# Handing v over by pairs of rows, and taking the LayerNorm sums in halves

### What does this kernel compute?

```python
zn = layer_norm(z, gamma_z, beta_z)                     # z: (1, 384, 384, 128)
w = softmax(einsum('bqkz,zh->bhqk', zn, w_z) + b_z + INF * (mask - 1), -1)   # 8 heads
mn = layer_norm(_gn(x), gamma_m, beta_m)                # over the 64 channels
v = (mn @ w_v + b_v).reshape(B, S, N, H, C)             # S = 512, N = 384, H * C = 256
o = einsum('bhqk,bskhc->bsqhc', w, v)
g = sigmoid(mn @ w_g + b_g).reshape(B, S, N, H, C)
out = x + (o * g).reshape(B, S, N, H * C) @ w_o + b_o
```

### What was edited?

The projection of v stands 7 rows ahead (V_ODD) and, for its third piece, 6 (V_EVEN), where it stood 9 and 8. average waits for the pair of rows that it needs, every second row, where it waited for a group of 8. v_hi checks at every pair that the buffer is free. project takes the transposed rows' check at its first two pieces (the second piece shares its PSUM bank with the transposes). The sum and the sum of squares of the LayerNorm are each taken in two halves of 12 values; the first half of the sum stands one step earlier than the whole sum stood, and the second half of the sum of squares one step later.

```diff
--- before.py
+++ after.py
@@ -45,6 +45,8 @@
 PERIOD = 2 * R
 FIRST = 16
 LEAD_X = 10
+V_ODD = 7
+V_EVEN = 6
 AFTER = 2
 
 
@@ -604,8 +606,8 @@
 
                 def v_hi(q, i):
                     wait(act, v_pe, it, 24, 3 * q + i + 1)
-                    if i == 0 and q % 4 == 0:
-                        wait(act, o_pe, it, PERIOD, 2 * q - R)
+                    if i == 0:
+                        wait(act, o_pe, it, PERIOD, 2 * q - 2 * R + 2)
                     u = 6 * (q % 4) + 2 * i
                     act.activation(vh[:, q // 4 % 2, u:u + 2, :].rearrange("p u n -> p (u n)"), ps_vx[i % 2][:, :],
                                    ACT.Copy).then_inc(vh_sb, 1)
@@ -621,13 +623,13 @@
                     store_hi(m)
                 gate_of(0)
                 if c % 2:
-                    if exists(it, c, 9):
-                        v_hi((c + 9) // 2, 0)
-                elif exists(it, c, 8):
-                    v_hi((c + 8) // 2, 2)
+                    if exists(it, c, V_ODD):
+                        v_hi((c + V_ODD) // 2, 0)
+                elif exists(it, c, V_EVEN):
+                    v_hi((c + V_EVEN) // 2, 2)
                 gate_of(1)
-                if c % 2 and exists(it, c, 9):
-                    v_hi((c + 9) // 2, 1)
+                if c % 2 and exists(it, c, V_ODD):
+                    v_hi((c + V_ODD) // 2, 1)
                 if exists(it, c, 0):
                     wait(act, gated_sb, it, PERIOD, c + 1)
                     wait(act, p_pe, it, PERIOD, c - 3)
@@ -827,11 +829,15 @@
 
                 passes(dve, t, measure)
 
-            def mean_of(m):
-                dve.tensor_reduce(ln_sum[:, :], xa[:, m % 2, :, :], axis=AX_X, op=ALU.add).then_inc(ln_summed, 1)
-
-            def variance_of(m):
-                dve.tensor_reduce(ln_ssq[:, :], sq, axis=AX_X, op=ALU.add).then_inc(ln_ssummed, 1)
+            HALF = R * T // 2
+
+            def mean_of(m, half):
+                rows = slice(half * HALF, half * HALF + HALF)
+                dve.tensor_reduce(ln_sum[:, rows], xa[:, m % 2, rows, :], axis=AX_X, op=ALU.add).then_inc(ln_summed, 1)
+
+            def variance_of(half):
+                rows = slice(half * HALF, half * HALF + HALF)
+                dve.tensor_reduce(ln_ssq[:, rows], sq[:, rows, :], axis=AX_X, op=ALU.add).then_inc(ln_ssummed, 1)
 
             def mean_out():
                 dve.tensor_scalar(ln_mean[:, :], ln_sum[:, :], 1.0 / C, None, ALU.mult).then_inc(ln_mean_ok, 1)
@@ -842,8 +848,9 @@
 
 
             dve.wait_ge(ln_scaled, 1)
-            mean_of(0)
-            dve.wait_ge(ln_summed, 1)
+            mean_of(0, 0)
+            mean_of(0, 1)
+            dve.wait_ge(ln_summed, 2)
             mean_out()
             dve.wait_ge(zrs_ready, NB - ITER + BEFORE_X)
             zlast = slice(N - (ITER - BEFORE_X) * ZB, N)
@@ -855,7 +862,8 @@
             biased(T - 1, 0)
             dve.wait_ge(ln_squared, 1)
             variance_of(0)
-            dve.wait_ge(ln_ssummed, 1)
+            variance_of(1)
+            dve.wait_ge(ln_ssummed, 2)
             variance_out()
             biased(T - 1, 1)
             normalised(T - 1, 0)
@@ -874,29 +882,35 @@
                                       vh[at].rearrange("p u n -> p (u n)"), op=ALU.subtract).then_inc(vl_sb, 1)
 
                 if c % 2:
-                    if exists(it, c, 9):
-                        v_lo((c + 9) // 2, 0)
-                elif exists(it, c, 8):
-                    v_lo((c + 8) // 2, 2)
+                    if exists(it, c, V_ODD):
+                        v_lo((c + V_ODD) // 2, 0)
+                elif exists(it, c, V_EVEN):
+                    v_lo((c + V_EVEN) // 2, 2)
                 if exists(it, c, 0):
                     wait(dve, o_pe, it, PERIOD, c + 1)
                     wait(dve, g_sb, it, 2 * PERIOD, 2 * c + 2)
                     dve.scalar_tensor_tensor(ps_o[c % 2], ps_o[c % 2], 1.0 / W_SCALE, gate[:, c % 2, :, :],
                                              ALU.mult, ALU.mult).then_inc(gated_sb, 1)
+                m = ln_group(it, c, {1: -8, 2: -2}, 20)
+                if m:
+                    wait(dve, ln_scaled, it, 2, m + 1)
+                    mean_of(m, 0)
                 m = ln_group(it, c, {1: -7, 2: -1}, 19)
                 if m:
-                    wait(dve, ln_scaled, it, 2, m + 1)
-                    mean_of(m)
-                    wait(dve, ln_summed, it, 2, m + 1)
+                    mean_of(m, 1)
+                    wait(dve, ln_summed, it, 4, 2 * m + 2)
                     mean_out()
                 m = ln_group(it, c, {1: -5, 2: 1}, 17)
                 if m:
                     wait(dve, ln_squared, it, 2, m + 1)
-                    variance_of(m)
-                    wait(dve, ln_ssummed, it, 2, m + 1)
+                    variance_of(0)
+                m = ln_group(it, c, {1: -4, 2: 2}, 16)
+                if m:
+                    variance_of(1)
+                    wait(dve, ln_ssummed, it, 4, 2 * m + 2)
                     variance_out()
-                if c % 2 and exists(it, c, 9):
-                    v_lo((c + 9) // 2, 1)
+                if c % 2 and exists(it, c, V_ODD):
+                    v_lo((c + V_ODD) // 2, 1)
                 if exists(it, c, 0):
                     wait(dve, ghi_sb, it, PERIOD, c + 1)
                     dve.tensor_tensor(gt[:, c % 4, 1, :, :], ps_o[c % 2], gt[:, c % 4, 0, :, :],
@@ -995,9 +1009,9 @@
                         return
                     if a == 0:
                         wait(pe, glo_sb, it, PERIOD, c - 1)
-                        if c % R == 0:
-                            wait(pe, vh_sb, it, 24, 12 * (c // R + 1))
-                            wait(pe, vl_sb, it, 24, 12 * (c // R + 1))
+                        if c % 2 == 0:
+                            wait(pe, vh_sb, it, 24, 3 * (c // 2) + 3)
+                            wait(pe, vl_sb, it, 24, 3 * (c // 2) + 3)
                     b, s = c // R % 2, c % R
                     for k in range(T):
                         for n, (v, w) in enumerate(((vh, wth), (vh, wtl), (vl, wth))):
@@ -1024,8 +1038,9 @@
                     last.then_inc(g_pe, 1)
 
                 def project(q, i):
-                    if i == 0:
-                        wait(pe, xt_sb, it, R, q + 1)
+                    if i < 2:
+                        known = not isinstance(it, int) or R * it + q + i < S // 2
+                        wait(pe, xt_sb, it, R, q + i + known)
                     if i != 1:
                         wait(pe, vl_sb, it, 24, 3 * q + i // 2)
                     for half in range(2):
@@ -1041,7 +1056,9 @@
                     m = q // 4
                     if q % 4 == 0:
                         wait(pe, xlo_done, it, 2, m + 1)
-                    wait(pe, vl_sb, it, 24, 3 * q - 1)
+                    if q == 1:
+                        pe.wait_ge(xt_sb, 1)
+                    wait(pe, vl_sb, it, 24, 3 * (q - 1) - 1)
                     for u in range(2 * T):
                         last = nc.tensor.transpose(ps_xt[:, u * P:(u + 1) * P],
                                                    xs[:, m % 2, 2 * (q % 4) + u // T, u % T, :], ident_h[:, :])
@@ -1066,15 +1083,15 @@
                     pe.wait_ge(wl_sb, 2 * T * T)
                 gate_of(0)
                 if c % 2:
-                    if exists(it, c, 9):
-                        project((c + 9) // 2, 0)
-                elif exists(it, c, 8):
-                    project((c + 8) // 2, 2)
+                    if exists(it, c, V_ODD):
+                        project((c + V_ODD) // 2, 0)
+                elif exists(it, c, V_EVEN):
+                    project((c + V_EVEN) // 2, 2)
                 average(1)
                 gate_of(1)
                 if c % 2:
-                    if exists(it, c, 9):
-                        project((c + 9) // 2, 1)
+                    if exists(it, c, V_ODD):
+                        project((c + V_ODD) // 2, 1)
                 else:
                     if exists(it, c, -2):
                         output(c - 2)
```

### Where does the old version spend its time?

The page is one execution under the profiler, slowest core; times in us unless marked ns, Lnnn a source line. Parts: engine busy times, 40 slices in busy tenths (PEclk is TensorE's granted clock), DMA queues, the critical chain, the costliest instruction groups (busy, mean ns, idle before and its releaser), DMA issues.

```text
span 3163.6 us, 159728 instructions
## 1 busy us (share of the span) xinstructions
PE 2920.2 (92%) x70202; PEld 2110.3 (67%) x70202; DVE 2232.6 (71%) x3477; ACT 1937.1 (61%) x3120; POOL 1733.0 (55%) x624
## 2 busy tenths in 40 slices
PE   6776747999999999999999999999999999999999
PEld 4554525777777777777777777777777777777776
DVE  6998985667666676666766666666676666666665
ACT  4555545666666666666666666666666666666664
POOL 4666556555555555555555555555555555555540
PEclk9888767999999999999999999999999999999999
DMA  8877720222221221122222212112222221211211
GB/s 324 341 285 308 312 84 22 63 63 63 63 63 54 62 62 54 54 63 63 63 63 63 60 57 59 57 54 63 63 63 63 63 58 58 61 56 53 63 43 43
DMA packets 213606, 287.38 MB, mean 91 GB/s; under 512 B 5366, under 2 KB 202104, under 8 KB 202248
## 3 DMA queue, kind: packets, MB, share of 16 engines
q1 hardware_dynamic: 211776, 276.84, 25.7%
q0 software_dynamic: 192, 0.59, 0.1%
q10 hardware_dynamic: 1032, 0.21, 0.0%
HBM read 227.29 MB, written 50.33 MB: 88 GB/s over the span
## 4 chain that ended last, share of the span: by engine, by line
PE 84%; DVE 8%; issue 4%; ACT 3%; POOL 2%; ACTq 0%; DVEq 0%; DMA 0%; POOLq 0%
PE pair L1006 46%; PE pair L1036 10%; PE pair L1022 9%; PE pair L955 4%; PE pair L1058 3%; PE pair L1060 2%; PE pair L1059 2%; PE pair L1046 2%; DVE reg_a L811 2%; PE pair L969 1%; DVE reg_o L782 1%; DVE pair L884 1%; DVE reg_g L902 1%; PE pair L962 1%; ACT reg_a L639 1%
## 5 line engine op out<-in xcount | busy, mean ns | idle before, releaser
L1006 PE MATMUL pair<-wth,reg_v 128*32 128x384 f16 x24576 | 1683.9, 327 | 25.3 <-ACT reg_v L610 18.1
L1006 PE MATMUL pair<-reg_w,reg_v 128*32 128x384 f16 x12288 | 1045.2, 326 | 0.0
L602 ACT ACTIVATE reg_g<-pair,wback 128x384 f32<-128x384 f32 x1024 | 593.5, 580 | 714.8 <-PE pair L1022 713.8
L873 DVE TENSOR_TENSOR reg_v<-pair,reg_v 128x512 f16<-128x512 f32 x768 | 529.3, 689 | 547.5 <-ACT reg_v L610 547.3
L1006 PEld LDWEIGHTS pair<-wth,reg_v 128*32 128x32 f16 x24576 | 677.9, 97 | 333.0 <-ACT reg_v L610 32.4
L902 DVE TENSOR_TENSOR reg_g<-pair,reg_g 128x768 f16<-128x768 f32 x512 | 488.9, 955 | 234.6 <-ACT reg_g L634 233.5
L884 DVE SCALAR_TENSOR_TENSOR pair<-pair,reg_g 128x768 f32<-128x768 f32 x512 | 493.0, 963 | 66.7 <-PE pair L1006 61.8
L634 ACT ACTIVATE reg_g<-pair 128x768 f16<-128x768 f32 x512 | 415.2, 811 | 174.7 <-DVE pair L884 141.2
L610 ACT ACTIVATE reg_v<-pair 128x512 f16<-128x512 f32 x768 | 454.2, 592 | 84.0 <-PE pair L1006 51.9
L491 POOL TENSOR_TENSOR reg_x<-reg_x 128x1512 f16<-128x1512 f32 x64 | 197.3, 3083 | 545.0 <-ACT reg_x L579 545.0
L486 POOL TENSOR_TENSOR ln_rstd<-ln_var,mhalf 128x24 f32<-128x24 f32 x64 | 268.6, 4197 | 319.8 <-DVE ln_var L840 319.8
(11 more groups left out here) (136 smaller groups left out, 4139.1 us busy)
## 6 DMA issues: line engine op xcount, KB each, us to landing
reg_v<-in_x SPq DMA_DIRECT2D x12, 4096.0 KB, 12.2
reg_x<-in_x SPq DMA_DIRECT2D x64, 768.0 KB, 4.7
reg_o<-in_x SPq DMA_DIRECT2D x64, 768.0 KB, 4.8
out<-reg_o SPq DMA_DIRECT2D x64, 768.0 KB, 5.0
reg_x<-in_L_conv_z SPq DMA_DIRECT2D x36, 1024.0 KB, 10.9
reg_z<-in_L_conv_z SPq DMA_DIRECT2D x36, 1024.0 KB, 11.6
mk<-in_L_conv_mask POOLq DMA_DIRECT2D x3, 192.0 KB, 2.8
reg_w<-in_L_conv_w_v ACTq DMA_DIRECT2D x1, 64.0 KB
```

The source lines that it names most:

```text
L602: act.activation(gate[:, s % 2, a, :], ps_g[:, 0:N], ACT.Sigmoid, scale=wback[:, 1:2]).then_inc(g_sb, 1)
L873: dve.tensor_tensor(vl[at].rearrange("p u n -> p (u n)"), ps_vx[i % 2][:, :], vh[at].rearrange("p u n -> p (u n)"), op=ALU.subtract).then_ ...
L1006: last = mm(ps_o[c % 2][32 * j:32 * j + 32, a, :], v[:, b, T * s + k, h * HC:(h + 1) * HC], w[:, k, h, :], start=k == 0 and n == 0, stop=k ...
```

### What were the times without the change?

| what | us |
|---|---|
| median of 3 runs | 3167.89 (3164.25 to 3168.35) |
| profiled execution, its own time | 3165.37 |
| span in the profile | 3163.6 |
| TensorE busy, whole span | 2920.2 (92%) |
| VectorE busy | 2232.6 (71%) |
| ScalarE busy | 1937.1 (61%) |
| GpSimd busy | 1733.0 (55%) |
| TensorE busy, 1000 to 1500 us | 488.93 of 500, granted clock 1.00 |
| TensorE busy, 440 to 500 us | 28.03 of 60, granted clock 0.50 to 0.52 |

### What was expected?

TensorE was taken to set the time, busy 488.9 of every 500 us. Terms: -4 us in the loop, -3 in the fill, +1.3, +3 and some 6 for tight groups, giving 3171 us, range 3159 to 3190.

### What happened to the run time?

Run time stayed within half a per cent, up by 0.29%.

The changed kernel took 3177.21 us (median of 9 runs, 3168.48 to 3183.22) against 3166.61 us (9 runs, 3164.01 to 3169.41): ratio 1.0029, 95% interval 1.0017 to 1.0042. It is slower by about 0.3%, and its runs scatter over 15 us where those of before scatter over 5. The profiled execution is the fastest of the nine (3168.48 us, span 3166.7 us), so its trace shows the loss at its mildest.

What follows compares the result with a forecast made beforehand.

Steps and rivals of the forecast that it cites:

- loss put at some 6 us: Steady row loop: LayerNorm's earlier half sum costs nothing or 0.1 to 0.3 us per group, likely some 6 us in all.
- gain in the loop put at some 4 us: Row loop: v's shorter lead removes only TensorE's 0.2 us wait for L639, some 4 us in all.
- VectorE's wait: Steady loop: the earlier half sum uses up VectorE's lead over TensorE almost exactly; nothing lost, or 0.1 to 0.3 us per group.
- that the stops at the seam stay: Row loop's seam: TensorE's waits, mostly once per turn, stay, since moving v changes none of its matmuls.
- 2 to 3 us gained ahead of row 0: Fill: the LayerNorm sum of group 1 queues behind fewer projections, gaining an estimated 2 to 3 us.
- 1.3 us of projection moved behind it: Fill: one pair of rows less is projected in the LayerNorm's shadow, costing about 1.3 us of TensorE later.
- 3 us lost as VectorE waits one row earlier: Fill: VectorE waits for LayerNorm data at row 4, so TensorE stops before row 6: some 3 us more.

### Why the prediction came out near, and where it was wrong

The forecast was 3171 us (3159 to 3190), within 0.2% of before or slower; the kernel measured 3177 us, 0.3% slower. The number was near by luck: two large errors cancelled. The loss put at some 6 us was about 36 (ratio 0.9916 without the halved sums, 1.0029 with them), and the gain in the loop put at some 4 us was about 27, counted with the loop at its new place.

**The main cause of the loss.** The change moves the first half of the LayerNorm sum one row earlier and, by shortening the code ahead of the row loop, moves the loop to another place in the blocks in which TensorE reads its instructions. Together they make TensorE's stop at the loop's seam (where the last instruction is followed by the first again) long, 3.2 to 3.6 us at 10 of 28 seams of the profiled execution, mostly with 3.4 us at half clock behind it. With that half alone put back to its old step the kernel took 3135.43 us (0.9913 of before) instead of 1.0029 of before, and a turn of the loop 82.32 instead of 83.49 us: 1.17 us times 29 turns is 34 us of the 37 us between the two ratios. The stop was 2.30 us on average against 1.61. With the loop alone put back to its old place it took 3127.88 us (0.9889); placed by the same means where it already stood, 3158.93 us (0.9989, runs from 3146 to 3186), still with long stops. Taking away either one removes the long stops and the loss.

**VectorE's wait was forecast, its harm was put in the wrong place.** The prediction held that the half sum would use up VectorE's lead over TensorE, and charged 0.1 to 0.3 us per group to the row that needs the result. VectorE did wait, 160.8 us over 52 groups, 3.1 us each, but the rows of that group lost nothing: every pair of rows takes 10.06 to 10.09 us. The lateness went on instead: ScalarE waits 1.0 us for VectorE's gating of the loop's last row, and its copy of the gate there starts 1.64 us before TensorE's last matmul ends and not 2.10 us. TensorE's last instructions of the turn wait for that copy, and its branch back begins 0.72 to 0.78 us before that end and not 0.97 us. With this loop's place the read of the loop's first block then starts 1.00 to 1.50 us behind the branch in a third of the turns, and ahead of it in the others. That the later branch is what makes the read late is argued from these times. What starts the read, so that the same times give a short stop in one turn and a long one in the next, the runs do not show.

**The step that failed: that the stops at the seam stay.** The prediction saw that TensorE's waits come mostly once per turn at the seam, and took them as fixed because the change removes no matmul. They are not fixed. The kernel before, with nothing but its TensorE loop moved to the place that the changed kernel has, took 3188.64 us (1.0090): the stops grew from 0.6 to 1.2 us to 1.8 to 2.4 us. In all runs the matmuls came back about 3.0 us after the instruction queue began to read the loop's first block.

**The gain from the handover of v was mis-sized.** It was put at some 4 us in the loop. With v handed over by pairs alone, the sums whole, the kernel took 3134.00 us (0.9916), about 27 us less, though it too has the new place. A turn fell from 83.19 to 82.30 us. Before, two pairs of rows in each turn, those around the sum of squares, took longer. The transposes that begin four successive pairs of rows, with the two small stops between them:

```profile
1030.17 0.50 PE L1046 MATMUL pair<-ident_h,reg_x 128*128 128x128 f16 x6
...
1040.23 0.50 PE L1046 MATMUL pair<-ident_h,reg_x 128*128 128x128 f16 x6
...
1050.17 0.20 PE L1058 MATMUL pair<-wo_hi,reg_g 128*128 128x64 f16 x1 [0.24 <-DVE reg_g L902]
1050.71 0.50 PE L1046 MATMUL pair<-ident_h,reg_x 128*128 128x128 f16 x6
...
1053.26 0.29 PE L1036 MATMUL pair<-wvg_hi,reg_a 128*32 128x256 f16 x4 [0.15 <-ACT reg_a L639]
...
1061.11 0.50 PE L1046 MATMUL pair<-ident_h,reg_x 128*128 128x128 f16 x6
```

10.06, 10.48 and 10.40 us: 0.75 us per turn (0.42 and 0.33 over 10.07), 22 us over 29 turns, of which the list of waits showed only 0.24 and 0.15. With the handover alone all pairs take 10.06 or 10.07 us. The prediction took the 0.2 us wait for the transposed rows' copy (L639), and left the wait for the low half (L902) beside it as it was. The first goes because a pair is now projected two rows longer after it was turned; the check at the first piece itself stays. The gain is not the handover's alone: with only the sums halved the excess fell from 0.75 to 0.14 us per turn, and the kernel took 3158.65 us (0.9989), as the stop at the seam grew by 0.36 us at the same time.

**The fill.** Forecast: 2 to 3 us gained ahead of row 0, 1.3 us of projection moved behind it, 3 us lost as VectorE waits one row earlier; net 1.3 us lost. The last term was right (the stop at row 6 grew from 6.60 to 9.57 us, 3.0 us). The gain ahead of row 0 was 4.1 us (31.35 against 35.49 us from the first transpose to the first average), which has the moved projection in it, and to the first seam the fill is 3.9 us shorter: the two other terms together were too cautious. One more stop that was not seen, 2.00 us with no releaser ("issue") just behind the loop's end, is gone after the change.

### What carries over to other kernels?

A loop whose instructions are read anew in every turn, as these 4364 are, can pay at its seam, and code ahead of the loop moves that price: here the same kernel, placed by hand, took 3159 us at one place and 3128 us at another. When a change of schedule gives a small loss, or runs that scatter more, look at the first matmul after the back edge before blaming the schedule, and fix the loop's place while comparing. And on an engine that works in order, beware of putting an operation ahead of its data even where the engine has time to wait: the lateness goes on to whatever stands behind it, until it meets a stage without slack. Here the kernel with that wait of 3.1 us lost nothing on the whole with the loop at one place, and about 1% with it at the other.

### What was not expected of the hardware?

- The time from the start of the read of the loop's first block to the first matmul is about 3.0 us in every run: 2.80 to 3.29 us at the 28 seams after, 2.81 to 3.28 us before, 2.81 to 3.29 us in the kernel before with its loop moved. What varies is when the read starts, from 2.9 us ahead of the last matmul's end to 0.7 us behind it.
- A stop of 2 to 3.6 us in an otherwise busy TensorE was often, but not always, followed by 3.4 us of granted clock 0.50, which costs about as much again as the longer stop: in the changed kernel 85.86 us from the seam that ends at 2083.16 us to the next, with long stops and a fall, against 82.1 to 82.7 us for turns between short stops.
- A list of waits can miss part of a loss: in the kernel before 0.75 us per turn stood in the distances of the transposes, 0.39 us of it in the waits named.
